# Causal retention by running state instead of the full lower triangle

**Profile.** One profiled execution on the slowest core, in us unless ns is written; L12 is line 12 of the kernel. 1 busy time (PEld: TensorE's weight loads), 2 busy tenths in 40 slices (PEclk: granted clock), 3 DMA queues, 4 the chain that ended last, 5 costly groups with the idle time before them and its releaser, 6 DMA issues.

```text
span 7919.4 us, 71154 instructions; the slowest of 8 cores (7898.9 to 7919.4 us)
## 1 busy us (share of the span) xinstructions
PE 5103.4 (64%) x19224; PEld 2053.9 (26%) x19224; DVE 3316.1 (42%) x10769; ACT 1408.4 (18%) x2413; POOL 86.2 (1%) x102
## 2 busy tenths in 40 slices
PE   4887876355765675675558878763557656755755
PEld 1222221222322322232212222212223222322322
DVE  4454554544233333423344545545443333334234
ACT  2000002122221221122020000021212212211220
POOL 0000000000000000000000000000000000000000
PEclk7666565566675676675656565655656766766756
DMA  2100000000000000000021000000000000000001
GB/s 54 14 4 9 4 1 0 12 7 11 7 7 7 11 4 7 11 4 1 32 58 12 5 9 4 1 0 12 9 9 7 7 7 11 4 7 11 4 0 43
DMA packets 114302, 84.75 MB, mean 11 GB/s; under 512 B 55519, under 2 KB 105058, under 8 KB 113922
## 3 DMA queue, kind: packets, MB, share of 16 engines
q0 software_dynamic: 101536, 45.49, 4.8%
q1 hardware_dynamic: 12386, 34.71, 1.3%
HBM read 108.90 MB, written 16.78 MB: 16 GB/s over the span
## 4 chain that ended last, share of the span: by engine, by line
PE 57%; DVE 27%; issue 10%; ACT 3%; DVEq 1%; DMA 1%; ACTq 0%; SPq 0%
PE PA L947 12%; PE PA L642 7%; PE PA L1075 6%; PE PB L1062 6%; PE PB L605 6%; PE PA L1174 4%; DVE gac L984 3%; DVE ztk L1138 3%; PE PBF L1152 3%; DVE zp L1157 2%; DVE sts L612 2%; DVE xT L1181 2%; PE PB L547 2%; PE PA L525 2%; ACT ETb L1067 1%
## 5 line engine op out<-in xcount | busy, mean ns | idle before, releaser
L947 PE MATMUL PA<-wb,xnT 128*128 128x320 bf16 x6144 | 1021.8, 336 | 201.7 <-ACT q5t L953 198.5
L1067 ACT ACTIVATE ETb<-PB,smc 128x512 bf16<-128x512 f32 x1024 | 695.4, 687 | 1519.6 <-PE PB L1062 1518.4
L947 PEld LDWEIGHTS PA<-wb,xnT 128*128 128x128 bf16 x6144 | 663.7, 109 | 544.5 <-issue 210.9
L605 PE MATMUL PB<-qtp,kTp 64*128 64x512 bf16 x1280 | 672.7, 578 | 144.1 <-DVE sts L612 72.3
L1152 PE MATMUL PBF<-identb,ztk 128*128 128x128 bf16 (+1 forms) x768 | 203.2, 265 | 815.6 <-DVE ztk L1138 569.6
L1075 PE MATMUL PA<-ETb,vag 128*65 128x512 bf16 x1024 | 620.9, 606 | 73.5 <-ACT ETb L1067 72.9
L953 ACT CAST q5t<-PA 128x320 bf16<-128x320 f32 x768 | 326.6, 426 | 1904.2 <-PE PA L947 1572.2
L642 PE MATMUL PA<-sts,vtok 128*64 128x512 bf16 x1280 | 625.3, 612 | 20.1 <-DVE sts L620 17.4
L1062 PE MATMUL PB<-qfT,kfT 64*128 64x512 bf16 x1024 | 576.0, 574 | 7.5 <-DVE smc L1049 6.6
L624 ACT ACTIVATE sts<-PB,gkcols 128x512 bf16<-128x512 f32 x256 | 176.0, 687 | 2057.8 <-PE PB L605 2057.8
L1095 DVE CAST oTb<-PA 65x1024 bf16<-65x1024 f32 x32 | 39.1, 1221 | 1113.3 <-PE PA L1075 1113.3
(11 more groups left out here) (217 smaller groups left out, 4517.5 us busy)
## 6 DMA issues: line engine op xcount, KB each, us to landing
wb<-Wkv POOLq DMA_DIRECT2D x32, 640.0 KB, 7.1
xs<-x SPq DMA_DIRECT2D x32, 512.0 KB
y<-ys SPq DMA_DIRECT2D x32, 512.0 KB
wb<-Wq POOLq DMA_DIRECT2D x16, 640.0 KB, 7.3
wqt<-Wqkv POOLq DMA_DIRECT2D x16, 256.0 KB, 4.5
wkt<-Wqkv POOLq DMA_DIRECT2D x16, 256.0 KB, 5.9
wvt<-Wqkv POOLq DMA_DIRECT2D x16, 256.0 KB, 6.6
wo_hat<-Wo_hat POOLq DMA_DIRECT2D x1, 1280.0 KB, 14.1
```

The costliest lines, as they stand in the source:

```text
L605: mmst = pr.emit("tensor", (lambda ss, t_, bs, ba: lambda te: te.matmul(PB[:, ba * 512:(ba + 1) * 512], kTp[bs:bs + 64, ss * 128:(ss + 1) ...
L947: mmq = pr.emit("tensor", (lambda aa, tt, bk, pa2: lambda te: te.matmul(PA[:, bk * 512:bk * 512 + 320], xnT[:, aa * T + tt * 128:aa * T + ...
L1067: ex_prev[j] = pr.emit("scalar", (lambda jj, p2, p_: lambda sc: sc.activation(out=ET[:, jj * 512:(jj + 1) * 512], in_=PB[:, p2 * 512:(p2 + ...
```

**Timings so far.**

| | before |
|---|---|
| median of 2 runs | 7940.16 us (7916.38 to 7963.93) |
| profiled execution, its own time | 7920.93 us |
| profiled execution, span of its slowest core | 7919.4 us |
| busy PE / PE weight loads / DVE / ACT | 5103.4 / 2053.9 / 3316.1 / 1408.4 us |
| L605, scores, PE: x1280 | 672.7 us busy, 144.1 us idle before it |
| L642, scores times v, PE: x1280 | 625.3 us busy, 20.1 us idle before it |
| L612, L631 on DVE and L624 on ACT, scaling | 282.0, 365.5 and 176.0 us busy |
| granted PE clock, 600 to 900 us (heads and projections) | 0.62 of full speed |

**Reference program.**

```python
def _decay_mask(nh, t, dtype):
    gamma = 1.0 - 2.0 ** (-5.0 - jnp.arange(nh, dtype=jnp.float32))
    idx = jnp.arange(t)
    diff = idx[:, None] - idx[None, :]
    mask = diff >= 0
    pow_ = gamma[:, None, None] ** jnp.where(mask, diff, 0).astype(jnp.float32)
    return (jnp.where(mask[None], pow_, 0.0).astype(dtype), gamma.astype(dtype))
...
qkv = x @ W_qkv
q, k, v = jnp.split(qkv, 3, axis=2)
q, k, v = (split_heads(q), split_heads(k), split_heads(v))
decay, gamma = _decay_mask(nh, t, x.dtype)
ret = jnp.einsum('bhtd,bhsd->bhts', q, k) * decay
inner = jnp.einsum('bhts,bhsd->bhtd', ret, v)
inner_decay = float(nh * hd)
cross = jnp.einsum('bhtd,hde->bhte', q, past_kv) * inner_decay
r = inner + cross
```

**Patch.** For each head the full triangle of score blocks becomes a walk over 16 chunks of 128 positions. Inside a chunk the scores of the 128 queries against the 128 keys are made, scaled, masked and multiplied with v. All earlier keys enter by a 64x64 state, the sum of k times v over the chunks so far, that multiplies the chunk's queries. The state is kept in f32 (Msb) and copied to bf16 (Mbf) for the matmul. For the state's update the keys are needed with positions on the partitions, so that k is transposed by 16 PE transposes for each pair, and scaled by DVE for each head (ktokS). ACT has no part in the heads any more. The chunks of one head use one half of PB only (bank = hh); the scores of a chunk wait for the addition that reads the last chunk's state update from the same bank (bank_rd). Lines that only write out debug copies, off here, are left out.

```diff
@@ -452,7 +452,8 @@
 def emit_retention(cx, b, ln_done):
     nc, pr, d = cx.nc, cx.pr, cx.d
     xT, xnT = cx.xT, cx.xnT
-    PA, PB = cx.PA, cx.PB
+    PA, PB, PBF = cx.PA, cx.PB, cx.PBF
+    identb = cx.identb
     e2b, gkcols, dmasks = cx.e2b, cx.gkcols, cx.dmasks
     pkvb = cx.pkvb
     with ExitStack() as ph:
@@ -463,7 +464,10 @@
         kTp = pe(nc.sbuf_tensor(f"kTp{b}", [128, T], BF16))
         gqB = pe(nc.sbuf_tensor(f"gqB{b}", [128, T], BF16))
         vtok = pe(nc.sbuf_tensor(f"vtok{b}", [128, T], BF16))
-        st_s = [pe(nc.sbuf_tensor(f"sts{b}{i}", [128, T], BF16)) for i in range(2)]
+        ktokS = pe(nc.sbuf_tensor(f"kts{b}", [128, T], BF16))
+        st_ch = pe(nc.sbuf_tensor(f"stc{b}", [128, 4 * 128], BF16))
+        Msb = pe(nc.sbuf_tensor(f"Msb{b}", [128, 64], F32))
+        Mbf = pe(nc.sbuf_tensor(f"Mbf{b}", [128, 64], BF16))
         dump = gqB
         stats = pe(nc.sbuf_tensor(f"stats{b}", [128, 32], F32))
         sm8 = pe(nc.sbuf_tensor(f"sm8{b}", [128, 40], F32))
@@ -569,16 +573,41 @@
             v_done = v_evs[-1]
             pair_free[p] = [kmm, v_evs[-1], v_evs[-2]]
 
-            for hh in range(DEV_HEADS):
+            ktr_prev = {}
+            ktok_evs = {}
+            for c in range(NT):
+                bank = c % 2
+                ktr = pr.emit("tensor", (lambda cc2, bk: lambda te: te.transpose(
+                    PBF[:, bk * 1024:bk * 1024 + 128],
+                    kTp[:, cc2 * 128:(cc2 + 1) * 128], identb[:, :]))(c, bank),
+                    waits=[ev_kT, ktr_prev.get(c - 2)])
+                e1 = pr.emit("vector", (lambda cc2, bk, pp: lambda v: v.tensor_scalar(
+                    out=ktokS[:, cc2 * 128:cc2 * 128 + 64],
+                    in0=PBF[:, bk * 1024:bk * 1024 + 64],
+                    scalar1=gkcols[:, (2 * pp) * 16 + cc2:(2 * pp) * 16 + cc2 + 1],
+                    scalar2=None, op0=OP.mult))(c, bank, p), waits=[ktr])
+                e2 = pr.emit("vector", (lambda cc2, bk, pp: lambda v: v.tensor_scalar(
+                    out=ktokS[:, cc2 * 128 + 64:(cc2 + 1) * 128],
+                    in0=PBF[:, bk * 1024 + 64:bk * 1024 + 128],
+                    scalar1=gkcols[:, (2 * pp + 1) * 16 + cc2:(2 * pp + 1) * 16 + cc2 + 1],
+                    scalar2=None, op0=OP.mult))(c, bank, p), waits=[ktr])
+                ktr_prev[c] = e2
+                ktok_evs[c] = (e1, e2)
+            for hh in range(2):
                 h = 2 * p + hh
                 base = 64 * hh
+                bank = hh
+                mz = pr.emit("vector", (lambda bs: lambda v: v.memset(
+                    Msb[bs:bs + 64, :], 0.0))(base),
+                    waits=(list(prev_inner) if (hh == 1 and prev_inner) else [])
+                          + [getattr(cx, "_taptok", None)])
+                mcast0 = pr.emit("vector", (lambda bs: lambda v: v.tensor_copy(
+                    out=Mbf[bs:bs + 64, :], in_=Msb[bs:bs + 64, :]))(base), waits=[mz])
                 cw = [ev_kT, cx.tok_pkvb, v_done]
                 if hh == 1:
                     cw += list(prev_inner)
-                elif prev_inner is not None:
-                    pass
                 cross_last = None
-                for blk in ([] if DEV_NOCROSS else range(4)):
+                for blk in range(4):
                     cross_last = pr.emit("tensor", (lambda bk, bs, pp: lambda te: te.matmul(
                         PA[bs:bs + 64, bk * 512:(bk + 1) * 512],
                         pkvb[bs:bs + 64, pp * 64:(pp + 1) * 64],
@@ -586,69 +615,55 @@
                         start=True, stop=False,
                         tile_position=((bs, bs) if bs else None)))(blk, base, p),
                         waits=cw if blk == 0 else [])
-                bank_ev = {0: None, 1: None}
-                blkctr = 0
-                sv_last = cross_last if cross_last is not None else kmm
-                pend_sv = None
-                for s in range(DEV_SMAX):
-                    tb0 = s // 4
-                    ev_of_tb = {}
-                    for tb in range(tb0, 4):
-                        bank = blkctr % 2
-                        w1 = [ev_qt, ev_kT] if tb == tb0 else []
-                        if bank_ev[bank] is not None:
-                            w1.append(bank_ev[bank])
-                        else:
-                            w1 += [v_evs[-1], v_evs[-2]] + list(prev_st_evs)
-                        if s == 0 and tb == tb0 and hh == 1:
-                            w1 += list(prev_inner)
-                        mmst = pr.emit("tensor", (lambda ss, t_, bs, ba: lambda te: te.matmul(
-                            PB[:, ba * 512:(ba + 1) * 512],
-                            kTp[bs:bs + 64, ss * 128:(ss + 1) * 128],
-                            qtp[bs:bs + 64, t_ * 512:(t_ + 1) * 512],
-                            start=True, stop=True))(s, tb, base, bank), waits=w1)
-                        if tb == tb0:
-                            r_off = 128 * (s % 4)
-                            ev = pr.emit("vector", (lambda ss, t_, hq, ba, r2: lambda v: v.scalar_tensor_tensor(
-                                out=st_s[ss % 2][:, t_ * 512 + r2:(t_ + 1) * 512],
-                                in0=PB[:, ba * 512 + r2:(ba + 1) * 512],
-                                scalar=gkcols[:, hq * 16 + ss:hq * 16 + ss + 1],
-                                in1=dmasks[:, 0:512 - r2],
-                                op0=OP.mult, op1=OP.mult))(s, tb, h, bank, r_off), waits=[mmst])
-                            ev_of_tb[tb] = [ev]
-                            if r_off:
-                                ev0 = pr.emit("vector", (lambda ss, t_, r2: lambda v: v.memset(
-                                    st_s[ss % 2][:, t_ * 512:t_ * 512 + r2], 0.0))(s, tb, r_off))
-                                ev_of_tb[tb].append(ev0)
-                        elif tb % 2 == 0:
-                            ev = pr.emit("scalar", (lambda ss, t_, hq, ba: lambda sc: sc.activation(
-                                out=st_s[ss % 2][:, t_ * 512:(t_ + 1) * 512],
-                                in_=PB[:, ba * 512:(ba + 1) * 512], func=AF.Identity,
-                                scale=gkcols[:, hq * 16 + ss:hq * 16 + ss + 1]))(s, tb, h, bank),
-                                waits=[mmst])
-                            ev_of_tb[tb] = [ev]
-                        else:
-                            ev = pr.emit("vector", (lambda ss, t_, hq, ba: lambda v: v.tensor_scalar(
-                                out=st_s[ss % 2][:, t_ * 512:(t_ + 1) * 512],
-                                in0=PB[:, ba * 512:(ba + 1) * 512],
-                                scalar1=gkcols[:, hq * 16 + ss:hq * 16 + ss + 1],
-                                scalar2=None, op0=OP.mult))(s, tb, h, bank), waits=[mmst])
-                            ev_of_tb[tb] = [ev]
-                        bank_ev[bank] = ev
-                        blkctr += 1
-                    if pend_sv is not None:
-                        sv_last = pend_sv()
-                    pend_sv = (lambda ss, evs: lambda: [pr.emit("tensor",
-                        (lambda s3, t_, bs: lambda te: te.matmul(
-                            PA[bs:bs + 64, t_ * 512:(t_ + 1) * 512],
-                            vtok[:, s3 * 128 + bs:s3 * 128 + bs + 64],
-                            st_s[s3 % 2][:, t_ * 512:(t_ + 1) * 512],
-                            start=False, stop=(s3 == 4 * t_ + 3),
-                            tile_position=(0, bs)))(ss, tb2, base),
-                        waits=evs[tb2] + [v_done]) for tb2 in range(ss // 4, 4)][-1]
-                        )(s, ev_of_tb)
-                if pend_sv is not None:
-                    sv_last = pend_sv()
+                bank_rd = None
+                mcast = mcast0
+                sv_last = cross_last
+                for c in range(NT):
+                    w1 = [ev_qt, ev_kT] + ([bank_rd] if bank_rd else list(prev_st_evs))
+                    mmst = pr.emit("tensor", (lambda cc2, bs, bk: lambda te: te.matmul(
+                        PB[:, bk * 512:bk * 512 + 128],
+                        kTp[bs:bs + 64, cc2 * 128:(cc2 + 1) * 128],
+                        qtp[bs:bs + 64, cc2 * 128:(cc2 + 1) * 128],
+                        start=True, stop=True))(c, base, bank), waits=w1)
+                    ev = pr.emit("vector", (lambda cc2, hq, bk, sl: lambda v: v.scalar_tensor_tensor(
+                        out=st_ch[:, sl * 128:(sl + 1) * 128],
+                        in0=PB[:, bk * 512:bk * 512 + 128],
+                        scalar=gkcols[:, hq * 16 + cc2:hq * 16 + cc2 + 1],
+                        in1=dmasks[:, 0:128],
+                        op0=OP.mult, op1=OP.mult))(c, h, bank, (2 * c + hh) % 4),
+                        waits=[mmst, sv_last])
+                    sv_last = pr.emit("tensor", (lambda cc2, bs, sl: lambda te: te.matmul(
+                        PA[bs:bs + 64, cc2 * 128:(cc2 + 1) * 128],
```

(46 more changed lines are left out.)

**Effect.** Faster: a run takes 2.6% less time than it did.

The changed kernel takes 7724.13 us (median of 11 runs, 7704.43 to 7774.81); the kernel before took 7939.1 us beside it (median of 10 runs, 7916.02 to 7963.93). The ratio is 0.974, with a 95% interval of 0.9715 to 0.9765: faster by 2.6%, 215 us by the medians. The forecast of 7585 us meant 355 us, and its range ended at 7710 us.

What follows compares the result with a forecast made beforehand. The PE-DVE chain, PE most of it, was taken to bound the heads; a pair would go from 91.1 to 61.4 + 7.3 = 68.7 us, 358 us less over 16 pairs, giving 7585 us, range 7450 to 7710 us.

Steps and rivals of the forecast that it cites:

- a chain of PE and DVE of 45.6 us for each head: Retention heads: bound by the PE-DVE chain, PE most of it; 32 heads a core, 1458 us in all.
- 16 chunks would follow each other without overlap: New heads: strictly serial chunks, each one's scores waiting for the last state's addition; 16 x 1.8 = 28.8 us a head.
- the new transposes of k would stand in the path: Before a pair's heads: serial, two DVE operations of about 0.2 us per chunk, with hand-overs 7.3 us a pair.
- the hand-overs: In a chunk: four between PE and DVE, 0.14 us towards PE and 0.04 to 0.14 us towards DVE.
- The chunk was sized at 1.8 us: Each chunk of a new head: scores, masking, three matmuls, addition and four hand-overs, 1.7 to 1.9 us together.
- the three matmuls in line: In a chunk, scores times v, state, update: last at 0.26 us, the two before at about 0.12 us each.
- weight loads that don't hide: Risk in the chunks, with slow hand-overs: above 2.5 us a chunk eats the gain, at 2.7 us about 8040 us.
- A floor for each small matmul: Rival for the chunk's three matmuls: 0.22 to 0.24 us each whatever the form; padding leaves 7710 to 7740 us.
- a wait of the state's matmul for the PSUM columns: Rival in the chunk: a matmul waits for the one before writing the same columns; padding leaves 7710 to 7740 us.
- the scores wait for the addition to the state: Rival for the long chunk: removing this wait gives a chunk of about 1.5 us, about 300 us less, 7420 us.
- a PE that idles more: Smaller risk, projections behind the heads: they start at the lower clock, costing some us for each pair.
- a cross term of 1 to 2 us: In each new head: added with 0.4 us for clearing the state to the chunks' 28.8 us, giving 30.7 us.

**Why the prediction was right in kind and wrong in size.**

**What was right.** The heads were bound by a chain of PE and DVE of 45.6 us for each head, with the work off the diagonal in it; taking that work out shortened the kernel. It was also foreseen that 16 chunks would follow each other without overlap, and that the new transposes of k would stand in the path. Measured, a head fell to 35.2 us and the transposes added 6.4 us for each pair of heads (7.3 us were forecast). The single durations (masking 351 ns, addition 218 ns, a 128-column matmul 264 ns) were met, and so were the hand-overs, but for the one from the state's update to the addition (0.18 us, where 0.04 to 0.14 us were forecast).

**The step that failed.** The chunk was sized at 1.8 us; it took 2.12 us. Within it the three matmuls in line were put at "the last at its full 0.26 us and the two before it at about 0.12 us each (a quarter of the 0.46 us that a 512-column matmul takes in a run of four)". They started 0.22 and 0.24 us apart. A run of four is four matmuls of one tile form. Here the form changes twice, from 128x64 to 64x64 and back, and each time the weight load of 0.12 to 0.13 us, which otherwise runs under the matmul before it, stands in the open. **These exposed loads are the main cause of the missing gain, and that was shown:** with the middle matmul padded by zeros to the 128x64 form, at the same place and with the same waits, the starts lay 0.08 and 0.11 us apart, a chunk took 1.85 us, and the kernel 7579.88 us where the changed kernel took 7724.13 us and 7585 us had been forecast. The prediction had named weight loads that don't hide as a risk, but for a chunk above 2.5 us; in its sum they cost nothing. With 512 chunks on a core, 0.27 us for each are 138 us; 355 - 215 = 140 us were missing. That these two agree so closely is luck in part. Of the missing time the distances make (0.46 - 0.24) x 512 = 113 us, and the padding gains more because it brings them to 0.19 us together, below the forecast. The longer hand-over to the addition cost some 45 us; against it stand the transposes, 0.9 us shorter for each pair than forecast, and the last chunk of each head, which has no update and takes 1.4 us.

The trace of before had shown this. At the end of a head scores (L605, 64x128) and scores times v (L642, 128x64) take turns, one 512-column matmul of each. From the chain of waits of the kernel before, late in the head:

```profile
674.42 0.99 PE PA L642 x2
...
675.95 0.56 PE PA L642
676.51 0.54 PE PB L605
```

Two weight loads of its timeline there:

```profile
676.98 0.13 PEld L642 LDWEIGHTS PA<-sts,vtok 128*64 128x64 bf16 x1 [0.44 <-issue]
...
677.54 0.10 PEld L605 LDWEIGHTS PB<-qtp,kTp 64*128 64x128 bf16 x1 [0.44 <-issue]
```

Where the forms alternate each matmul takes 0.54 to 0.56 us. In a row of one form two take 0.99 us and four 1.84 us: each further one adds 0.43 us, and the one at the change of form still takes 0.56 us. So the 0.46 us that the forecast divided by four was an average that spread one change over four matmuls. The 0.11 to 0.13 us between 0.43 us and the alternating ones is the exposed load: 0.13 + 0.43 = 0.56 us for L642, 0.10 + 0.43 = 0.53 us for L605, which leaves about 0.01 us for anything else that a change of form might cost. On a 512-column matmul that is over a quarter, on a 128-column one it doubles the price. The price of a short matmul must be read from a place where the forms alternate as they will. In the new heads the two forms differ in rows only (128 and 64); no run changes the columns alone.

The Trainium skill, TensorEngine Tiling (Array Packing), Key Properties, says that changing the tiling mode, and not only the tile, drains TensorE; the distances of 0.22 and 0.24 us with a change of form and of 0.08 and 0.11 us without agree with it. The Trainium skill, TensorE: Matmul & The Clock Gate, What overlaps and what doesn't, says that a weight load overlaps a running matmul only where the row groups differ; with all three on all 128 rows the load began together with the matmul before, so that here the measurement decides against that rule.

**Rivals.** A floor for each small matmul, or a wait of the state's matmul for the PSUM columns that scores times v has just written, is out: padded with zeros it still adds to these columns, and starts 0.08 us behind. That the scores wait for the addition to the state is in the chain too, but it isn't where the forecast went wrong: it was in the sum, at its right size. With the update in the other half of PSUM, so that this wait is gone, the kernel took 7631.7 us, 92 us less and not 300 us, because DVE does the addition, the copy of the state and the next masking in order. With the state's matmul moved under the masking the kernel took 7535.28 us, 189 us less: its exposed load and its streaming leave the chain, and what remains, two matmuls of one form, starts 0.08 us apart.

**The clock.** It was feared that a PE that idles more would start the following projections at the lower clock. Little of that came: the q projections behind the heads took 468 ns for each matmul where 456 ns were measured before, 0.4 us for the 32 of a pair. In the heads there was little to lose. Windows of the kernel before (second head of a pair) and of the changed kernel (first head of a pair): length, then busy time of PE, PEld, DVE, ACT, POOL with their counts, then the granted clock, DMA share, GB/s.

```profile
684.70:730.00 45.30, 41.16 (x83) 8.55 (x83) 22.18 (x43) 5.50 (x8) 0.00 (x0) 0.50 0.00 0
```

```profile
610.10:645.30 35.20, 17.38 (x68) 8.06 (x67) 12.45 (x53) 0.00 (x0) 0.00 (x0) 0.50 0.06 7
```

Both run at a granted clock of 0.50, the level of 1.2 GHz, whether PE is busy for 41.16 of 45.30 us or for 17.38 of 35.20 us. Not all heads before were like this one: about a tenth of their score matmuls and of those with v took 0.37 to 0.39 us, where most took 0.58 to 0.63 us, and the shortest head took 42.3 us; all 32 together took 1450 us, so that the forecast's 1458 us were well sized.

**The transposes.** With the transposes left out for seven of the eight pairs of each sequence the kernel took 7596.41 us in place of 7724.13 us, 128 us less; 109 us of this lie in the stretches of the profile that hold these 14 pairs. A pair pays 6.4 us for the transposes and 0.8 us for the lower clock of the cross term behind them, which the forecast held in a cross term of 1 to 2 us. So the 16 pairs give back about 115 us of what the shorter heads win, close to the forecast (16 x 7.3 us = 117 us), with a smaller price for the transposes alone.

**What to carry to other kernels.**

When large matmuls are replaced by short ones, count a short one at its streaming plus its weight load wherever the tile form changes from the matmul before, as it was here at a granted clock of 0.50; look in the trace at whether the weight load starts with its own matmul or with the one before it. Padding a small operand with zeros to its neighbours' form costs nothing that the chain sees and won 144 us here; moving it under another engine's operation won 189 us. Busy time taken off an engine (669 us here) says little where the new chain makes that engine wait in every round: count the round, and multiply.

**What was not expected of the hardware.**

A PE that was busy for nine tenths of the time with matmuls of 64 rows or 64 columns was granted 0.50 of full speed in a head of the kernel before (684.7 to 730 us), while the projections ran faster (0.85 between 599 and 634 us); why is not shown. The stage of sixteen transposes between the v projections and the cross term, 7.1 us with PE busy for 3.7 us, was enough to let the cross term run at 1.84 us in place of 1.02 us. And the accumulation of a matmul onto PSUM columns that the matmul right before it writes cost no wait that shows: padded to one form, the two started 0.08 us apart.
